# Both layer normalisations of a WKV + mixture-of-experts kernel move from GpSimd to VectorE

## What was changed

The normalisations on GpSimd, and the three on ScalarE inside the steps, become VectorE instructions with the same operands. In a step they stand behind the statistics and ahead of the residual. ScalarE keeps the first normalisation of tiles 0 and 2.

```diff
 @block.gpsimd
-            def second_norm(t):
-                pool.wait_ge(rs2_ready, t + 1)
-                wait(pool, x2T_ready, t - 1)
-                nc.gpsimd.tensor_scalar(x2n[:, t % 2, :], xa[:, t, :], nm[:, t:t + 1], rs2[:, t:t + 1],
-                                        ALU.add, ALU.mult).then_inc(x2n_ready, 1)
-
-            def first_norm(t):
-                g, j = divmod(t, GB)
-                pool.wait_ge(nmr_ready, g + 1)
-                nc.gpsimd.tensor_scalar(kn[:, g, j, :], xa[:, t, :], rstd[:, t:t + 1], nmr[:, t:t + 1],
-                                        ALU.mult, ALU.add).then_inc(kn_ready, 1)
-            for t in (1, 3):
-                first_norm(t)
...
             for s in range(STEPS):
                 if at(s, LAG_RATIO) is not None:
                     ratio(at(s, LAG_RATIO))
-                if at(s, LAG_NORM) is not None:
-                    second_norm(at(s, LAG_NORM))
-                g, j = s // GB + 1, s % GB
-                if g < NG and j < 3:
-                    first_norm(g * GB + j)
                 if at(s, LAG_STATES) is not None:
                     denominator(at(s, LAG_STATES))
 @block.scalar
-                if g < NG and j == 2:
-                    first_norm(g * GB + 3)
 @block.vector
+            def first_norm(t):
+                g, j = divmod(t, GB)
+                dve.wait_ge(nmr_ready, g + 1)
+                nc.vector.tensor_scalar(kn[:, g, j, :], xa[:, t, :], rstd[:, t:t + 1], nmr[:, t:t + 1],
+                                        ALU.mult, ALU.add).then_inc(kn_ready, 1)
+
+            def second_norm(t):
+                dve.wait_ge(rs2_ready, t + 1)
+                wait(dve, x2T_ready, t - 1)
+                nc.vector.tensor_scalar(x2n[:, t % 2, :], xa[:, t, :], nm[:, t:t + 1], rs2[:, t:t + 1],
+                                        ALU.add, ALU.mult).then_inc(x2n_ready, 1)
...
             minus_mean(0)
+            first_norm(1)
+            first_norm(3)
...
                 t, u = at(s, LAG_RESIDUAL), at(s, LAG_STATES)
+                if at(s, LAG_NORM) is not None:
+                    second_norm(at(s, LAG_NORM))
+                g, j = s // GB + 1, s % GB
+                if g < NG:
+                    first_norm(g * GB + j)
                 if t is not None:
                     residual(t)
```

## The computation

```
# front part: layer norm, WKV recurrence over time, residual
k = layernorm(x); v = ctx                  # per token, over 512 channels
w = -exp(time_decay); u = time_first       # per channel
a_t = exp(w) a_{t-1} + exp(k_t) v_t        # and b_t the same without v
y_t = (a_{t-1} + exp(u + k_t) v_t) / (b_{t-1} + exp(u + k_t))
x = x + y
# back part: layer norm, router, 2 of 8 experts for all tokens
h = layernorm(x)
logits = h @ gate_w.T
sel = top_k(logits.sum(tokens), 2); rw = softmax(logits[:, sel])
x = x + sum_k rw[k] * (gelu(h @ w1[sel[k]] + b1) @ w2[sel[k]] + b2)
```

## The kernel as it stood

| | |
|---|---|
| median of 3 runs | 811.68 us (811.15 to 811.73) |
| span of the profiled execution | 809.6 us |
| busy, share of the span | PE 91%, DVE 51%, ACT 37%, POOL 21% |
| DVE busy in 20-40, 40-60, 60-80, 80-100, 100-120 us | 20.00, 19.93, 20.00, 20.00, 14.16 us |
| POOL busy in the same | 12.61, 17.55, 20.00, 20.00, 11.17 us |
| ACT busy in the same | 10.29, 11.58, 12.95, 13.59, 13.09 us |
| PE busy in the same | 7.85, 10.04, 11.70, 10.01, 12.81 us |
| first expert weights asked for | at 121.9 us |

### Profiler output for the unedited kernel

One profiled execution on the slowest core, in us unless ns is written; L12 is line 12 of the kernel. 1 busy time (PEld: TensorE's weight loads), 2 busy tenths in 40 slices (PEclk: granted clock), 3 DMA queues, 4 the chain that ended last, 5 costly groups with the idle time before them and its releaser, 6 DMA issues.

```text
span 809.6 us, 10485 instructions
## 1 busy us (share of the span) xinstructions
PE 734.3 (91%) x3513; PEld 356.1 (44%) x3513; DVE 412.7 (51%) x649; ACT 296.3 (37%) x459; POOL 170.0 (21%) x147
## 2 busy tenths in 40 slices
PE   3345469879999999999999999999999999999998
PEld 2335454334444444444444444444444444444443
DVE  6999968876355324542455235522552255223222
ACT  4556664342224322332234222422242224222220
POOL 2689940989840000000000000000000000000000
PEclk9565769989999999999999999999999999999999
DMA  9200005102000200030003000300030000000112
GB/s 323 96 2 0 1 1 182 52 3 101 1 1 4 101 0 1 0 104 0 0 0 104 0 0 0 104 0 0 0 104 0 0 0 1 0 1 7 47 52 104
DMA packets 17095, 30.27 MB, mean 37 GB/s; under 512 B 800, under 2 KB 2984, under 8 KB 17072
## 3 DMA queue, kind: packets, MB, share of 16 engines
q1 hardware_dynamic: 16896, 29.89, 10.6%
q10 hardware_dynamic: 176, 0.09, 0.0%
HBM read 25.78 MB, written 4.19 MB: 37 GB/s over the span
## 4 chain that ended last, share of the span: by engine, by line
PE 78%; DVE 8%; POOL 6%; issue 3%; DMA 2%; ACT 1%; SPq 0%; DVEq 0%; POOLq 0%
PE ps L1134 13%; PE ps L1136 13%; PE ps L1135 13%; PE ps L1093 12%; PE ps L1092 12%; PE ps L1091 12%; POOL arena_s L434 3%; DVE arena_v L955 2%; POOL arena_t L419 2%; POOL arena_y L428 1%; DMA xa<-in_x_dram 1%; DVE arena_t L675 1%; DVE arena_t L683 1%; POOL arena_y L440 1%; DVE bn L643 1%
## 5 line engine op out<-in xcount | busy, mean ns | idle before, releaser
L612 ACT ACTIVATE arena_t<-ps,bias,gsc 128x512 f32<-128x512 f32 x128 | 99.0, 774 | 339.0 <-PE ps L1093 339.0
L955 DVE SCALAR_TENSOR_TENSOR arena_v<-arena_t,scale,arena_v 128x512 f16<-128x512 f32 x128 | 108.3, 855 | 196.4 <-ACT arena_v L616 196.4
L1134 PE MATMUL ps<-arena_y,arena_v 128*128 128x512 f16 x512 | 195.0, 381 | 9.8 <-DVE xa L972 8.1
L1135 PE MATMUL ps<-arena_y,arena_v 128*128 128x512 f16 x512 | 194.8, 381 | 0.0
L1136 PE MATMUL ps<-arena_y,arena_v 128*128 128x512 f16 x512 | 194.8, 380 | 0.0
L1093 PE MATMUL ps<-xh,arena_y 128*128 (+1 forms) x496 | 188.0, 379 | 0.0
L1092 PE MATMUL ps<-xl,arena_y 128*128 (+1 forms) x496 | 188.0, 379 | 0.0
L1091 PE MATMUL ps<-xh,arena_y 128*128 (+1 forms) x496 | 188.0, 379 | 0.0
L972 DVE SCALAR_TENSOR_TENSOR xa<-ps,rwd,xa 128x512 f32<-128x512 f32 x128 | 95.1, 749 | 164.7 <-PE ps L1136 163.6
L616 ACT ACTIVATE arena_v<-arena_t,scale 128x512 f16<-128x512 f32 x128 | 92.4, 722 | 7.5 <-DVE scale L841 1.3
L1134 PEld LDWEIGHTS ps<-arena_y,arena_v 128*128 128x128 f16 (+1 forms) x512 | 50.2, 98 | 71.9 <-DVE xa L972 6.9
(11 more groups left out here) (131 smaller groups left out, 541.7 us busy)
## 6 DMA issues: line engine op xcount, KB each, us to landing
stage<-in_L_ffn_w_dram SPq DMA_DIRECT2D x15, 1024.0 KB, 5.2
arena_v<-in_ctx_dram SPq DMA_DIRECT2D x4, 1024.0 KB, 13.9
out_dram<-xa SPq DMA_DIRECT2D x16, 256.0 KB, 2.0
xa<-in_x_dram SPq DMA_DIRECT2D x3, 1024.0 KB, 11.9
xa<-in_x_dram SPq DMA_DIRECT2D x4, 256.0 KB, 3.6
stage<-in_L_ffn_w_dram SPq DMA_DIRECT2D x4, 256.0 KB, 3.6
arena_t<-in_L_ffn_b_dram SPq DMA_DIRECT2D x2, 256.0 KB, 7.0
b1rows<-in_L_ffn_b_dram ACTq DMA_DIRECT2D x1, 64.0 KB
```

The lines of the kernel that those rows point to most:

```text
L612: nc.scalar.activation(g32[:, f, :], psA[f], ACT.Gelu_apprx_tanh, scale=gsc[:, par, f:f + 1], bias=bias[:, par, f:f + 1]).then_inc(g_ready, 1)
L955: nc.vector.scalar_tensor_tensor(hl[:, bass.ds(n, 1), f, :].rearrange("p a t -> p (a t)"), g32[:, f, :], scale[:, par, HID:HID + 1], hh[:, ...
L1134: nc.tensor.matmul(psB[t], hid_h, w2h[:, par, f, :], start=(f == 0), stop=False)
L1135: nc.tensor.matmul(psB[t], hid_h, w2l[:, par, f, :], start=False, stop=False)
```

## On the chip

Slower: a run takes 2.0% more time than it did.

The changed kernel takes 828.32 us (median of 4 runs, 827.68 to 828.70), the kernel before 811.70 us on the same chip: ratio 1.0205, 95% interval 1.0191 to 1.022. That is 16.6 us slower. One of the four executions of the kernel with another access order, further down, took 2,696 us and the other three 833.9 to 834.8 us; only those three are compared.

A forecast was written before the change was run, and what follows sets the result against it. Up to about 120 us VectorE and GpSimd were both held to be full, on the path to the router. Adding 0.5 + 8 + 4 us, less something for steps that hide the wait, gave 821 us, range 814 to 826.

The forecast's parts named there:

- The direction: Whole kernel: slower after the change, chance 0.88; faster 0.07, within 0.2% 0.05.
- both mechanisms: Steps: VectorE normalisations wait for GpSimd, about 8 us; last tiles: VectorE waits in order for rs2, about 4 us.
- the waiting in the sum: In most of the 16 steps, the new normalisation waits behind the start of GpSimd's denominator: about 8 us.
- the tail: VectorE waits in order for rs2 before the next residual: 2.8 us per tile against 1.75, some five tiles, about 4 us.
- The wait per step: The new normalisation behind the denominator's start waits 0.5 to 1.05 us in most of the 16 steps.
- the added work: 30 tensor_scalar on VectorE, about 0.4 us each, 12 us in all, mostly paid back by ended waits and shorter steps.
- its own bracket: Normalisation's wait beside the denominator: 0.5 to 1.05 us in most of the 16 steps, put at about 8 us.
- the terms 0.5, 8 and 4: Path to the router, in us: moved work net 0.5, normalisations waiting for GpSimd 8, VectorE waiting for rs2 at the end 4.
- The other side: If tensor_scalar runs freely beside GpSimd and the tail finds slack, shorter steps win: about 809.5 us; chance of faster 0.07.
- That reading: GpSimd's normalisation takes 2.65 us beside VectorE's scans, 0.77 when left alone, so most of it was waiting.

## Review

### Why the prediction was wrong, and where it was right

The forecast was 821 us with a range of 814 to 826; the kernel takes 828.3, 16.6 us more than before where 9.3 were forecast. The direction and both mechanisms hold; the waiting in the sum was too small.

**The main cause: VectorE's tensor_scalar and GpSimd's two-operand instructions exclude each other, and the change puts the one right behind the start of the other.** The prediction had this, inferred from a VectorE instruction of four elements a partition that took 1.13 us beside the denominator. Runs show it three ways. With GpSimd's denominators and ratios cut to 8 of 256 elements a row, and VectorE's instructions left as they were, the kernel took 813.1 us, 15.2 less. With the normalisations merely moved within the step, behind the instructions that read PSUM, it took 818.5. With each normalisation in the slower form that also sums its row, which does not wait, it took 823.5. The plain form takes 0.54 us alone and 1.31 to 1.40 beside GpSimd in the later steps (once 1.48). The Trainium skill says the same on the page SBUF — State Buffer, section Who interferes with whom: VectorE's tensor_scalar can take the port pair that it shares with GpSimd, the loser blocks for the whole instruction, and the form that writes out its accumulator does not take it. This case's traces agree: 1.31 us for the one, 0.80 for the other.

**The step that failed: the waiting, put at about 8 us, less something for steps that hide it.** The trace of the changed kernel gives it directly. A normalisation needs 0.45 us to the next start when nothing holds it up; what the 20 normalisations of the 16 steps (one tile each, counted from numerator to numerator) take beyond that is 12.6 us:

| steps | waiting | longer than before |
|---|---|---|
| 6 with a first normalisation | 1.7 us | 1.4 us |
| 4 with both | 6.2 us | 6.1 us |
| 5 with a second normalisation | 3.9 us | 4.3 us |
| the last one, already part of the tail, behind the last numerator | 0.8 us | within the tail's 4.1 us |

The wait per step was forecast at 0.5 to 1.05 us. It was 0.3 in the six early steps, 0.8 in the six late ones, and 1.7 in three of the four with both, because there the engines alternate: second normalisation behind the denominator, ratio behind it, first normalisation behind the ratio. Two waits in one step are what the forecast left out. Two of those four steps, 6.1 us each before, were even held to get shorter and pay for the added work; they became 7.5 us each. The forecast's 8 us were also the low end of its own bracket, since 16 steps at 0.5 us make 8. And nothing was hidden: the terms 0.5, 8 and 4 add up to 12.5 us, of which the forecast took off about 3 with no reading behind them, while the steps grew by as much as the waits in them, 11.8 us. What was measured adds up to 0.7 at the start, 11.8 in the steps and 4.1 in the tail, 16.6 us.

**What the short GpSimd run holds beyond that.** Its 15.2 us are more than the 12.6, because it also ends two waits of the small four-element instruction (1.13 us each, 0.17 in that run), which were there before the change too, and about 0.6 us of the first scans.

**Right: the added work is paid back.** Thirty instructions of 0.4 to 0.45 us, 13 us, were held to be near zero on balance (0.5 us), since VectorE loses its own waits and GpSimd no longer sets the pace. The table bears this out: beyond their waits the steps are no longer than before, and 0.7 us are left at the start. Of VectorE's own waits, the sixteen numerators took 14.9 us in all before and 11.6 after, and the sixteen first scans 25.6 and 20.2, so 8.6 us ended there. A late numerator of the kernel before:

```profile
101.46 1.03 DVE L683 SCALAR_TENSOR_TENSOR arena_t<-arena_t,ebonus 128x512 f32<-128x512 f32 x1
```

And one of the changed kernel, with the same operands:

```profile
101.47 0.73 DVE L660 SCALAR_TENSOR_TENSOR arena_t<-arena_t,ebonus 128x512 f32<-128x512 f32 x1
```

With GpSimd short, the kernel is 1.5 us above before; take off the 3.9 us of the tail and add the 1.9 us of the small instruction's waits, and the work alone comes out about 0.5 us below before.

**The tail, the steps behind the last scans: the mechanism right, its sum in part by luck.** VectorE takes its instructions in order; with the normalisation ahead of the residual it stands still until ScalarE has the tile's scale. 2.8 us per tile against 1.75 were forecast and 2.79 seen, and with the order changed in these steps alone the kernel took 824.4 us, 3.9 less. But the parts given for the 2.8 (0.68, 1.5 and 0.4 us) add up to 2.6, the negated mean (0.17 us) being left out, and 1.05 us more on some five tiles make 5.3 us and not the 4 that were put down. The stretch grew by 4.1 us, and that holds 0.8 us of waiting for GpSimd. What shortened the rest of it was not looked into, so the agreement of 4 with 4.1 says little.

**The other side** (tensor_scalar free beside GpSimd, 809.5 us) did not come about.

### What to carry to other kernels

When work moves between two engines that can exclude each other, count its waits, not only its length, and count them per instruction: two movable instructions in a row can meet two of the other engine's, as in three of the four steps with both. Then the place in the program decides: here the same 30 instructions cost 9.8 us less behind the PSUM-reading ones, under which GpSimd can run. And an instruction that waits for another engine does not belong ahead of one that the other engine is waiting for: look at the steps of the tail apart from the full ones.

### What was not expected of the hardware

Access order did not free the instruction. With the 512 elements taken at a stride of 128, tensor_scalar slowed from 0.55 to 0.84 us alone and still waited (1.58 us beside GpSimd); 834.4 us in all. I had held that it would lose the fast form and with it the wait.

What lifts the wait is the form: the one that also writes a row sum is slower alone (0.80 us) and was never held up. Constants in place of per-partition scalars do not lift it (1.31 us in both cases), though alone the instruction is faster with them (0.43 against 0.55 us).

Before the change GpSimd was the one that waited: its normalisation, 0.77 us alone, took 2.65 us beside VectorE's scans. That reading was the forecast's own; no run tests which of VectorE's instructions hold it up.
